# Decay rows and the diagonal of V from GpSimd to DVE, and a later, denser spreading of the big weights

## The chip, the cores and the metric

The kernel runs as one program on 8 cores of one Trainium2 chip (two dies, cores 0 to 3 and 4 to 7). Each core works on its own 4 of the 32 sequences, and the cores exchange nothing. The metric is the device time of the slowest core in microseconds (us). In the text, PE is TensorE's matmul stream, ACT is ScalarE, DVE is VectorE, POOL is GpSimd and SP is the queue that issues nearly all transfers.

## The reference

Four layers are added to a stream `x` of 32 sequences, 256 steps and 256 channels, one after the other; `cond` is a vector of 256 for each sequence.

```
h_next = tanh(x_t @ Wx.T + h @ Wh.T);            x += h          # layer 0: 256 steps in sequence
a  = clip(alpha, ALPHA_LO, ALPHA_HI)                             # layer 1: 256 steps in sequence
Vz = V * (1.0 - eye(256))
ut = a * (ut - st) + (1.0 - a) * (x_t @ W.T + st @ Vz)
st = (ut - 1.0 > 0);                             x += st
x += (shared_out + routed_out) / 4               # layer 2: 2 shared and 8 routed experts, the best 2 by a router
x += (c_t * state) @ Wo + bo                     # layer 3: convolution with taps made of cond, then a linear scan over time
```

The change touches the preparation of layer 1's weights (`a`, `1 - a`, `Vz`) and that of layer 2's weights.

## The kernel before, in words

**Slots.** All four layers run interleaved in one program of 316 slots. Slot `g` does step `g` of layer 0 and step `s = g - 10` (`LAG`) of layer 1, and parts of the expert layer from slot 29 on. In this document a slot begins at the start of its tanh on ACT, L808. Each engine has its own instruction stream, written out slot by slot; an instruction that waits holds back everything behind it on its engine.

**The chain of layer 0.** PE multiplies the 12 pairs of a step (L562, tile `rnn_bank`): 8 that need only the high halves `h_split[0]`, which ACT writes in L808, and then 4 that need the low halves `h_split[1]`, which DVE makes in L1052 from ACT's exact copy (L809). The next slot's tanh follows these 4. So a late L1052 delays the next slot, and so does anything on ACT that is still running.

**The chain of layer 1.** PE adds 8 products into `spike_bank`, DVE takes the membrane (L1043) and the spikes (L1046) from it, and ahead of the next step the membrane is multiplied by the decay, on DVE (L1057) or on ACT (L800). `kept_by_dve` (L299) picks the engine for each slot out of two estimates of load, which count the pieces of that slot.

**Layer 1's weights.** All values are split into a high and a low fp16 half. POOL clips alpha to `a_row` (L1162), makes `keep_row = 64 (1 - a)` (L1163), clears V's diagonal (L1167, two blocks), makes `kept_diag` from `a_row` (L1169, two blocks) and `minus_a` (L1170, L1171). DVE scales W by `keep_row` (L904, slot 4) and V (L1069, two instructions, slot 6). POOL waits for that and adds the diagonal (L1174, two instructions). ACT and DVE then write the halves: W's in L817 (slot 5) and L907 (slot 7), V's in L820 (slot 8) and L1060 (slot 9). PE needs all of these in slot 10, where step 0 of layer 1 begins with 12 products of the inputs (L602) and 12 of V.

**The big weights.** Layer 2's weights are 14,336 columns, brought from HBM in 14 stages of 1,024 columns over 7 buffers (L539, SP queue). They are split in 56 pieces of 256 columns: ACT writes the high half (L814), and DVE the low one (L1077), except for pieces 3, 7, 11 and so on, whose low half POOL makes one slot later in two instructions (L1214, L1216). `pieces_at` (L197) puts piece `j` into slot `j + 5`, so that slots 5 to 60 have one piece each. PE waits in `weights` (L619) for the pieces that a part of the first chunk's experts reads; in slot 58 the hidden part of unit 11 needs pieces up to 53.

## Time and profile before

| | us |
|---|---|
| median of 3 runs (382.8 to 386.6) | 382.84 |
| the profiled execution's own time | 382.95 |
| its span, on the slowest core, 5 | 380.8 |
| spans of the eight cores | 377.1 to 380.8 |
| PE busy | 348.3 (91%) |
| DVE busy | 294.3 (77%) |
| ACT busy | 261.1 (69%) |
| POOL busy | 217.8 (57%) |

The span runs from the first to the last instruction of one core; the time of the execution is 2.15 us longer than the longest span. Shares of busy time are means over stages with different limits, so the rows further down are taken from single stretches. In the timeline a row gives start, duration, engine, line and operation, and in brackets how long the engine stood idle before it and what ended that. Instructions of one engine overlap a little, so that the next may start before the end of the one ahead.

### The profile page before, as it was taken

How to read it: one execution, taken by the hardware profiler on the slowest of the kernel's cores; microseconds unless marked ns; L12 is line 12 of the kernel's file. 1: busy time of each engine (PE TensorE's matmuls, PEld its weight loads, DVE VectorE, ACT ScalarE, POOL GpSimd, SP SyncE). 2: the span in 40 equal slices, each digit the busy share in tenths (PEclk: the TensorE clock that was granted, in tenths of full speed). 3: DMA queues.
4: the chain of work that ended last, by engine and by line, in shares of the span. 5: the costliest groups of instructions: out<-in, count | busy, mean ns of one | idle time of the engine just before them, and what ended most of it. 6: DMA issues, size and time to landing. Idle time of an engine off the chain costs nothing.

```text
span 380.8 us, 22428 instructions; the slowest of 8 cores (377.1 to 380.8 us)
## 1 busy us (share of the span) xinstructions
PE 348.3 (91%) x8918; PEld 333.6 (88%) x8918; DVE 294.3 (77%) x1654; ACT 261.1 (69%) x1233; POOL 217.8 (57%) x412
## 2 busy tenths in 40 slices
PE   2589989899999999999999899999999998959896
PEld 2477978799999999999999899899999997959785
DVE  3666688768656799866577699998788989997884
ACT  3554687767667677776577777886877786864814
POOL 2765557832551266438734596577545765993750
PEclk9999999999999999999999999999999999987999
DMA  8994321002000200020002000010001001000003
GB/s 185 295 300 159 114 60 32 4 5 53 11 4 4 60 3 4 7 59 6 3 3 61 3 5 4 5 59 4 4 3 61 4 5 54 8 29 4 2 2 110
DMA packets 6871, 17.13 MB, mean 45 GB/s; under 512 B 1776, under 2 KB 3056, under 8 KB 6768
## 3 DMA queue, kind: packets, MB, share of 16 engines
q1 hardware_dynamic: 6688, 15.70, 14.1%
q8 instruction: 71, 1.16, 1.2%
q14 instruction: 32, 0.26, 0.3%
q10 hardware_dynamic: 80, 0.00, 0.0%
HBM read 14.62 MB, written 1.08 MB: 41 GB/s over the span
## 4 chain that ended last, share of the span: by engine, by line
PE 68%; DVE 20%; issue 4%; ACT 3%; DMA 3%; POOL 0%; SPq 0%; DVEq 0%; ACTq 0%; POOLq 0%
PE rnn_bank L562 21%; PE hid_bank L562 20%; PE spike_bank L562 14%; PE y_bank L562 13%; DVE dve_bank L1006 4%; DVE hid_lo L1106 3%; DMA rows<-big_w 2%; DVE u_mem L1043 2%; DVE w_split L1077 2%; DVE h_split L1052 1%; DVE spikes L1046 1%; DMA small<-small_w 1%; DVE minus_kept L1057 1%; ACT h_split L808 1%; ACT minus_kept L800 0%
## 5 line engine op out<-in xcount | busy, mean ns | idle before, releaser
L562 PE MATMUL rnn_bank<-h_split,wh_split 128*128 128x40 f16 (+3 forms) x3060 | 130.8, 182 | 13.4 <-DVE h_split L1052 5.7
L562 PEld LDWEIGHTS rnn_bank<-h_split,wh_split 128*128 128x128 f16 x3060 | 109.9, 98 | 22.4 <-DVE h_split L1052 9.6
L562 PE MATMUL hid_bank<-stream_split,w_split 128*128 128x128 f16 (+1 forms) x1728 | 120.3, 215 | 4.9 <-DVE act_g L1086 4.0
L562 PEld LDWEIGHTS hid_bank<-stream_split,w_split 128*128 128x128 f16 x1728 | 93.4, 99 | 5.2 <-DVE act_g L1086 4.2
L808 ACT ACTIVATE h_split<-rnn_bank 128x8 f16<-128x8 f32 x255 | 45.1, 177 | 71.6 <-PE rnn_bank L562 69.2
L562 PE MATMUL spike_bank<-spikes,v_split 128*128 128x40 f16 (+3 forms) x2040 | 91.7, 180 | 1.0 <-DVE spikes L1046 0.9
L562 PE MATMUL y_bank<-hid_hi,w_split 128*128 128x128 f16 (+1 forms) x864 | 91.0, 215 | 1.2 <-DVE hid_lo L1106 0.8
L1043 DVE TENSOR_TENSOR u_mem<-spike_bank,minus_kept 128x8 f32<-128x8 f32 x256 | 41.7, 163 | 61.7 <-PE spike_bank L562 56.7
L1241 POOL TENSOR_TENSOR tap_sum<-tap_sum,tap_product 128x128 f32<-128x128 f32 (+2 forms) x114 | 65.3, 582 | 27.7 <-ACT tap_product L861 27.3
L1230 POOL TENSOR_TENSOR hid<-hid,gates_all 128x256 f32<-128x256 f32 (+1 forms) x72 | 58.1, 809 | 38.1 <-ACT hid L838 23.9
L562 PE MATMUL y_bank<-hid_lo,w_split 128*128 128x128 f16 (+1 forms) x432 | 75.0, 215 | 0.0
L1006 DVE SCALAR_TENSOR_TENSOR dve_bank<-stream,small,dve_bank 128x128 f32<-128x128 f32 (+2 forms) x212 | 73.4, 387 | 0.0
L562 PEld LDWEIGHTS spike_bank<-spikes,v_split 128*128 128x128 f16 x2040 | 70.5, 97 | 1.8 <-DVE spikes L1046 1.7
L562 PEld LDWEIGHTS y_bank<-hid_hi,w_split 128*128 128x128 f16 x864 | 66.4, 98 | 2.0 <-DVE hid_lo L1106 1.3
L800 ACT ACTIVATE minus_kept<-u_mem,minus_a 128x4 f32<-128x4 f32 x242 | 58.3, 291 | 14.0 <-DVE u_mem L1043 12.8
L1106 DVE TENSOR_TENSOR hid_lo<-hid,hid_hi 128x256 f16<-128x256 f32 (+1 forms) x108 | 52.2, 484 | 0.9 <-ACT hid_hi L846 0.8
L861 ACT ACTIVATE tap_product<-stream,small 128x128 f32<-128x128 f32 (+2 forms) x114 | 48.7, 434 | 0.1
L846 ACT ACTIVATE hid_hi<-hid 128x256 f16<-128x256 f32 (+1 forms) x108 | 41.9, 390 | 6.3 <-POOL hid L1230 3.4
L1052 DVE TENSOR_TENSOR h_split<-rnn_bank,h_split 128x8 f16<-128x8 f32 x255 | 39.6, 155 | 5.8 <-ACT rnn_bank L809 5.8
L809 ACT ACTIVATE rnn_bank<-rnn_bank 128x8 f32<-128x8 f32 x255 | 43.9, 172 | 0.0
L562 PEld LDWEIGHTS y_bank<-hid_lo,w_split 128*128 128x128 f16 x432 | 41.7, 98 | 0.0
L1046 DVE SCALAR_TENSOR_TENSOR spikes<-spike_bank,minus_kept 128x8 f16<-128x8 f32 x256 | 39.5, 154 | 0.0
(144 smaller groups left out, 454.8 us busy)
## 6 DMA issues: line engine op xcount, KB each, us to landing
rows<-big_w SPq DMA_DIRECT2D x14, 512.0 KB, 9.1
gates_all<-gates_scratch SPq DMA_DIRECT2D x7, 512.0 KB, 3.9
stream<-x_t SPq DMA_DIRECT2D x1, 896.0 KB, 14.0
small<-small_w SPq DMA_DIRECT2D x1, 772.0 KB, 8.6
small<-small_w SPq DMA_DIRECT2D x1, 571.0 KB, 11.3
gates_all<-gates_scratch SPq DMA_DIRECT2D x2, 256.0 KB, 3.5
out_t<-stream SPq DMA_DIRECT2D x2, 256.0 KB, 2.5
small<-small_w SPq DMA_DIRECT2D x1, 384.0 KB, 3.4
```

What stands on the lines that cost most here:

```text
L562: last = nc.tensor.matmul(out, w, v, start=first and j == 0, stop=j == len(pairs) - 1, skip_group_check=True)
L800: nc.scalar.activation(minus_kept[(s + 1) % 2][:, k, :], u_mem[:, k, :], ACT.Copy, scale=minus_a[:, k, 0:1]).then_inc(kept, 1)
L808: nc.scalar.activation(h_split[0][:, :, step(g + 1)], at, ACT.Tanh, scale=1.0 / W_SCALE).then_inc(h_hi_done, 1)
L809: nc.scalar.activation(h_exact_of(g + 1), at, ACT.Tanh, scale=1.0 / W_SCALE).then_inc(h_ready, 1)
L861: nc.scalar.activation(to[:, kd, 0:n], stream[:, kd, at:at + n], ACT.Copy, scale=taps[:, kd, k:k + 1]).then_inc(product_done, 1)
L1006: ins = nc.vector.scalar_tensor_tensor(out, window, taps[:, kd, k:k + 1], total, ALU.mult, ALU.add)
L1043: nc.vector.tensor_tensor(u_mem[:], sums, minus_kept[s % 2][:], ALU.subtract).then_inc(membrane, 1)
L1046: nc.vector.scalar_tensor_tensor(spikes[:, :, step(s)], sums, W_SCALE, minus_kept[s % 2][:], ALU.subtract, ALU.is_gt).then_inc(spiked, 1)
L1052: nc.vector.tensor_tensor(h_split[1][:, :, step(g + 1)], h_exact_of(g + 1), h_split[0][:, :, step(g + 1)], ALU.subtract).then_inc(h_lo_don ...
L1106: nc.vector.tensor_tensor(hid_lo[n % SPLITS][:, :, tokens], hid[n % HIDS][:, :, tokens], hid_hi[n % SPLITS][:, :, tokens], ALU.subtract).t ...
L1230: nc.gpsimd.tensor_tensor(hid[n % HIDS][:, :, tokens], hid[n % HIDS][:, :, tokens], gate, ALU.mult).then_inc(gated, 1)
L1241: nc.gpsimd.tensor_tensor(to, to, tap_product[a % 2][:, kd, 0:n], ALU.add).then_inc(product_added, 1)
```

## The change

DVE makes `a_row` and `keep_row` in slot 3, scales V in slot 4 (before: slot 6), scales W in slot 5 (before: 4) and adds V's diagonal in slot 6. POOL still clears the diagonal and makes `kept_diag`. The high half of W is written in slot 6 (before: 5) and its low half in slot 7 as before; V's halves are written in slots 7 and 8 (before: 8 and 9). The pieces begin in slot 7, one for each slot and two in slots 11, 19, 27, 35, 43 and 51, so that piece 55 is done in slot 56 and not in 60. Pieces 0 to 13 are one or two slots later than before, pieces 14 to 22 are where they were, and from piece 23 on each is one to four slots earlier. By the new loads `kept_by_dve` gives two decays more to DVE, those of slots 31 and 45, and leaves the others as they were.

```
-PIECES_FROM = 5
+PIECES_FROM = 7
-W_SPIKE_AT = (4, 5, 7)
-SCALE_V_AT, START_X1_AT = 6, 5
-V_AT, COND_AT, ROUTER_AT = 8, 14, 13
+KEEP_AT, SCALE_V_AT, ADD_DIAG_AT = 3, 4, 6
+W_SPIKE_AT, START_X1_AT = (5, 6, 7), 5
+V_AT, COND_AT, ROUTER_AT = 7, 14, 13
...
 def pieces_at(g):
-    return [g - PIECES_FROM] if 0 <= g - PIECES_FROM < PIECES else []
+    first, end = [at - PIECES_FROM + (at + 4) // SPIKE_STEPS - (PIECES_FROM + 4) // SPIKE_STEPS for at in (max(g, PIECES_FROM), max(g + 1, PIECES_FROM))]
+    return range(min(first, PIECES), min(end, PIECES))
...
-                    act.wait_ge(spike_prep, V_PREP)
+                    act.wait_ge(v_scaled, 2 * KD)
                     nc.scalar.activation(v_split[0][:], v_in, ACT.Copy).then_inc(v_hi_done, 1)
...
-                    dve.wait_ge(spike_prep, KEEP_PREP)
+                    dve.wait_ge(keep_made, 2)
                     ins = nc.vector.tensor_tensor(w_in, w_in, both(keep_row), ALU.mult)
...
+                if g == KEEP_AT:
+                    dve.wait_ge(spike_loaded, 16)
+                    nc.vector.tensor_scalar(a_row[:], alpha_row, A_LO, A_HI, ALU.max, ALU.min).then_inc(keep_made, 1)
+                    dve.wait_ge(keep_made, 1)
+                    nc.vector.tensor_scalar(keep_row[:], a_row[:], -W_SCALE, W_SCALE, ALU.mult, ALU.add).then_inc(keep_made, 1)
+                if g == ADD_DIAG_AT:
+                    dve.wait_ge(spike_prep, DIAG_PREP)
+                    dve.wait_ge(v_scaled, KD)
+                    for k in range(KD):
+                        own = v_in[:, k, k * P:(k + 1) * P]
+                        nc.vector.tensor_tensor(own, own, kept_diag[:, k, :], ALU.add).then_inc(v_scaled, 1)
                 if g == SCALE_V_AT:
-                    dve.wait_ge(spike_prep, KEEP_PREP + KD)
+                    dve.wait_ge(keep_made, 2)
+                    dve.wait_ge(spike_prep, OFF_DIAG_PREP)
...
-            prepared(nc.gpsimd.tensor_scalar(a_row[:], alpha_row, A_LO, A_HI, ALU.max, ALU.min))
-            prepared(nc.gpsimd.tensor_scalar(keep_row[:], a_row[:], -W_SCALE, W_SCALE, ALU.mult, ALU.add))
...
+            pool.wait_ge(keep_made, 1)
             for k, block_ in enumerate(diag_blocks):
                 prepared(nc.gpsimd.tensor_tensor(kept_diag[:, k, :], on_diag, a_row[:, block_], ALU.mult))
...
-            pool.wait_ge(v_scaled, KD)
-            for k, block_ in enumerate(diag_blocks):
-                prepared(nc.gpsimd.tensor_tensor(v_in[:, k, block_], v_in[:, k, block_], kept_diag[:, k, :], ALU.add))
```

## Rows read from the trace of the kernel before

**Rows 1.** The view of cores: span and mean granted TensorE clock of two cores.
```profile
core 4: 380.4 us, clock 0.994
core 5: 380.8 us, clock 0.991
```

**Rows 2.** Timeline of ACT, core 5, slots 4 to 11: start us, us, instruction, idle before.
```profile
11.45 0.18 ACT L808 ACTIVATE h_split<-rnn_bank 128x8 f16<-128x8 f32 x1 [0.57 <-PE rnn_bank L562]
12.27 0.18 ACT L808 ACTIVATE h_split<-rnn_bank 128x8 f16<-128x8 f32 x1 [0.57 <-PE rnn_bank L562]
13.63 0.42 ACT L814 ACTIVATE w_split<-rows 128x256 f16<-128x256 f32 x1 [1.12 <-DMA rows<-big_w]
...
14.48 0.16 ACT L808 ACTIVATE h_split<-rnn_bank 128x8 f16<-128x8 f32 x1
...
17.21 0.63 ACT L820 ACTIVATE v_split<-small 128x512 f16<-128x512 f32 x1 [0.19 <-POOL small L1174]
...
17.94 0.18 ACT L808 ACTIVATE h_split<-rnn_bank 128x8 f16<-128x8 f32 x1
...
18.80 0.18 ACT L808 ACTIVATE h_split<-rnn_bank 128x8 f16<-128x8 f32 x1 [0.30 <-PE rnn_bank L562]
...
20.62 0.18 ACT L808 ACTIVATE h_split<-rnn_bank 128x8 f16<-128x8 f32 x1 [1.27 <-PE rnn_bank L562]
```

**Rows 3.** Timeline of ACT, core 4: slots 5 and 11.
```profile
14.32 0.18 ACT L808 ACTIVATE h_split<-rnn_bank 128x8 f16<-128x8 f32 x1 [0.57 <-PE rnn_bank L562]
...
21.44 0.18 ACT L808 ACTIVATE h_split<-rnn_bank 128x8 f16<-128x8 f32 x1 [1.28 <-PE rnn_bank L562]
```

**Rows 4.** Timeline of DVE, core 5, slots 4 to 9.
```profile
11.73 0.17 DVE L1052 TENSOR_TENSOR h_split<-rnn_bank,h_split 128x8 f16<-128x8 f32 x1 [0.65 <-ACT rnn_bank L809]
11.87 0.69 DVE L904 TENSOR_TENSOR small<-small,keep_row 128x512 f32<-128x512 f32 x1
...
14.91 0.75 DVE L1069 TENSOR_TENSOR small<-small,keep_row 128x256 f32<-128x256 f32 x2
...
15.99 0.86 DVE L907 TENSOR_TENSOR w_spike_split<-small,w_spike_split 128x512 f16<-128x512 f32 x1
...
17.38 0.15 DVE L1052 TENSOR_TENSOR h_split<-rnn_bank,h_split 128x8 f16<-128x8 f32 x1
...
18.30 0.69 DVE L1060 TENSOR_TENSOR v_split<-small,v_split 128x512 f16<-128x512 f32 x1
```

**Rows 5.** Timeline of POOL, core 5, the preparation of layer 1.
```profile
10.28 1.07 POOL L1162 TENSOR_SCALAR a_row<-small 128x256 f32<-128x256 f32 x1 [2.61 <-DMA small<-small_w]
...
11.92 1.49 POOL L1167 TENSOR_TENSOR small<-small 128x128 f32<-128x128 f32 x2
13.48 0.98 POOL L1169 TENSOR_TENSOR kept_diag<-small,a_row 128x128 f32<-128x128 f32 x2
...
15.82 1.36 POOL L1174 TENSOR_TENSOR small<-small,kept_diag 128x128 f32<-128x128 f32 x2 [0.39 <-DVE small L1069]
```

**Rows 6.** Timelines of PE and DVE, core 5, slot 58.
```profile
74.37 0.34 PE L562 MATMUL hid_bank<-stream_split,w_split 128*128 128x64 f16 x6 [0.90 <-DVE w_split L1077]
...
73.86 0.41 DVE L1077 SCALAR_TENSOR_TENSOR w_split<-rows,w_split 128x256 f16<-128x256 f32 x1
```

**Rows 7.** The view of line L1077 over the whole span: ns min/median/max, first and last start.
```profile
L1077 DVE SCALAR_TENSOR_TENSOR w_split<-rows,w_split x42: 404/425/915, 14.1 to 75.6; 128x256 f16<-128x256 f32 x42
```

**Rows 8.** Timeline, core 5: a piece on DVE beside one on POOL.
```profile
32.53 0.71 POOL L1216 TENSOR_TENSOR w_split<-rows,w_split 128x256 f16<-128x256 f32 x1
...
32.62 0.90 DVE L1077 SCALAR_TENSOR_TENSOR w_split<-rows,w_split 128x256 f16<-128x256 f32 x1
```

**Rows 9.** Timeline of PE, core 5: a wait in slot 45 for the low half.
```profile
61.22 0.27 PE L562 MATMUL rnn_bank<-h_split,wh_split 128*128 128x40 f16 x4 [0.37 <-DVE h_split L1052]
```

**Rows 10.** The view of waits, core 5, 40 to 77 us: total us, times, longest.
```profile
PE rnn_bank L562 <- DVE h_split L1052: 2.7, 9, 0.5
```

**Rows 11.** Timeline of PE, core 5, slot 18.
```profile
28.67 0.37 PE L562 MATMUL spike_bank<-stream_split,w_spike_split 128*128 128x32 f16 x7 [1.27 <-issue]
```

More of the change, by code:

```diff
@@ L427, in build @@
         wx_lo_done, v_hi_done, v_lo_done = sem("wx_lo_done"), sem("v_hi_done"), sem("v_lo_done")
+        keep_made = sem("keep_made")
         u_scaled, v_scaled = sem("u_scaled"), sem("v_scaled")
@@ L493, in build @@
         both = lambda row: row[:].rearrange("p (k n) -> p k n", k=1).broadcast_to((P, KD, D))
-        KEEP_PREP = 2
-        RNN_READY, V_PREP, SPIKE_PREP = 2, 10, 13
+        OFF_DIAG_PREP, DIAG_PREP = KD, 2 * KD
+        RNN_READY, SPIKE_PREP = 2, 2 * KD + 5
         POST_COPIES = 4
@@ L1161, in _ @@
             pool.wait_ge(spike_loaded, 16)
-            prepared(nc.gpsimd.tensor_scalar(a_row[:], alpha_row, A_LO, A_HI, ALU.max, ALU.min))
-            prepared(nc.gpsimd.tensor_scalar(keep_row[:], a_row[:], -W_SCALE, W_SCALE, ALU.mult, ALU.add))
-            assert n_prep[0] == KEEP_PREP, n_prep
             diag_blocks = [slice(k * P, (k + 1) * P) for k in range(KD)]
@@ L1167, in _ @@
                 prepared(nc.gpsimd.tensor_tensor(v_in[:, k, block_], v_in[:, k, block_], off_diag, ALU.mult))
+            assert n_prep[0] == OFF_DIAG_PREP, n_prep
+            pool.wait_ge(keep_made, 1)
             for k, block_ in enumerate(diag_blocks):
                 prepared(nc.gpsimd.tensor_tensor(kept_diag[:, k, :], on_diag, a_row[:, block_], ALU.mult))
+            assert n_prep[0] == DIAG_PREP, n_prep
             prepared(nc.gpsimd.tensor_scalar(minus_a[:], alpha_col, A_LO, A_HI, ALU.max, ALU.min))
             prepared(nc.gpsimd.tensor_scalar(minus_a[:], minus_a[:], -1.0, None, ALU.mult))
-            pool.wait_ge(v_scaled, KD)
-            for k, block_ in enumerate(diag_blocks):
-                prepared(nc.gpsimd.tensor_tensor(v_in[:, k, block_], v_in[:, k, block_], kept_diag[:, k, :], ALU.add))
-            assert n_prep[0] == V_PREP, n_prep
             pool.wait_ge(u_scaled, 1)
```

## The prediction, written before the result was known

> **What bounds the kernel now.** I read the view of cores first, then the timelines of ACT, DVE and POOL over the first 20 us, then the waits from 40 to 77 us. The two longest spans are 380.4 and 380.8 us, on cores 4 and 5 [rows 1], so whatever is gained must be gained on both. The chain of layer 0 sets the pace from slot 0 on. Where nothing disturbs it, a slot lasts 0.82 us (11.45 to 12.27) in the narrow steps and 0.86 us (17.94 to 18.80) in the full ones [rows 2]. Slots 5 to 10 together last 20.62 - 12.27 = 8.35 us on core 5 [rows 2] and 21.44 - 14.32 = 7.12 us on core 4 [rows 3]. The difference is one event: ACT stood 1.12 us until stage 0 had landed at 13.6, with the tanh of slot 6 queued behind the piece [rows 2]. Undisturbed, six such slots and the 24 products of layer 1's start would take less than 7 us, so both cores lose time here. The other place is slots 31 to 60. There PE waits for the low half of `h_split` nine times, 2.7 us in all [rows 10], because DVE still has pieces and splits ahead of L1052, and once, in slot 58, 0.90 us for a piece that is made in that very slot [rows 6].
>
> **The head, slots 3 to 10.** I go through core 5, whose tanh of slot 5 starts at 12.27 [rows 2].
> - Slot 3: the weights of layer 1 have landed by 10.28 [rows 5]. `a_row` and `keep_row` are 256 columns each. Their nearest rows are V's scalings, two such in 0.75 us [rows 4]; so at most 0.75 us with the wait between them, from about 11.0 to 11.7. The next L1052 is due at 11.73, just before L904 [rows 4]. This costs nothing while DVE is idle there, and 0.75 us if it were not.
> - POOL no longer makes the rows (they held it from 10.28 to 11.9) and clears V's diagonal at once: 1.49 us [rows 5], ending at 11.8. DVE's scaling of V in slot 4 now waits for that. It follows L1052 at about 11.85 and lasts to 12.6, so the L1052 of slot 5 starts at 12.6 and the tanh of slot 6 0.56 us later (as 17.38 to 17.94 shows [rows 2, 4]), at 13.15.
> - Slot 5: layer 1's W is scaled for 0.69 us [rows 4], to about 13.55. The L1052 of slot 6 starts then instead of at 13.43; slot 7 begins at 14.1. No piece stands in slots 5 and 6, so stage 0's landing at 13.6 holds up nobody.
> - Slot 6: the diagonal is added by DVE in two instructions of 128 columns. `kept_diag` takes POOL 0.98 us [rows 5] and is there at 12.9. POOL's own additions took 1.36 us [rows 5]; on DVE each is half a scaling of V, 0.2 us. DVE is free at 14.2, before the next L1052.
> - Slot 7: piece 0 and V's high half (0.63 us [rows 2]) keep ACT until 15.15, where slot 8 begins instead of at 14.95. DVE makes W's low half (0.86 us [rows 4]) and piece 0 (0.43 us [rows 7]) until 15.5, so slot 9 begins at 16.05.
> - Slot 8: V's low half (0.69 us [rows 4]) and piece 1 keep DVE until 16.55; slot 10 begins at 17.1.
> - Slot 10: V's halves are complete at 16.3, so PE starts layer 1 without its wait. Before, the slot lasted 20.62 - 18.80 = 1.82 us [rows 2], with PE waiting for V's low half until 18.99 (18.30 + 0.69 [rows 4]); without the wait it lasts about 1.53. Slot 11 begins at 18.63.
>
> That is 6.36 us for slots 5 to 10: a gain of 2.0 us on core 5 and of 0.75 on core 4. The bounds are 0 on core 4, if POOL's clearing ends 0.5 us later and each L1052 behind it moves along, and 1.2, if DVE's backlog does not form.
>
> **The pairs of slots 11 and 19.** Both pieces are DVE's in each. One more piece is 0.34 us of DVE (a scaling of the same width adds that much within its pair [rows 4]); most of it falls into idle time before the next membrane. I take 0.15 us lost for the two together, with 0 and 1.0 as bounds.
>
> **Slot 58.** Piece 53 is done in slot 54. The wait of 0.90 us [rows 6] goes, and next in line is only the loop of tanh and low half, which was ready in that slot. The wait is one of the chain itself, so all of it counts. Gain 0.9 us.
>
> **Slots 31 to 56.** DVE has one piece less here (22 for 23), but not where it hurts most. Slot 45 loses its piece on DVE, and with it the wait of 0.37 us [rows 9]. Slots 32, 36, 40, 44 and 48 get one that POOL had; in 40, 44 and 48 DVE was idle for longer than a piece, in 32 and 36 it was not, which costs about 0.3 and 0.1. Slots 43 and 51 have two on DVE and cost 0.34 and 0.2. In slots 27 and 35 ACT alone has the pair, into idle time. The slots 57 to 60, now free, were already at the length of the loop. Net 0.5 us lost; bounds: 0.5 gained and 1.6 lost. The two decays that move from ACT to DVE are one short instruction each in slots where DVE has lost a piece; I take nothing.
>
> **Transfers.** SP's issues from stage 7 on wait for the pieces of the stage seven before. Piece 3 comes on POOL at about the same absolute time as before, and from stage 7 on a piece is more than 25 slots behind its buffer's release. I cost this at nothing; what hides it is that distance. The wait in slot 18, where PE had 1.27 us of issue with nothing to wait for [rows 11], stays in its slot.
>
> **The sum.** Core 5: 2.0 - 0.15 + 0.9 - 0.5 = 2.25 us less, 378.55. Core 4: 0.75 - 0.15 + 0.9 - 0.5 = 1.0 less, 379.4, which makes it the slowest. That is 1.4 us under the span of 380.8, and 382.95 - 1.4 = 381.55 for the profiled execution. The median of 382.84 is 0.1 lower, so I say 381.5 us.
>
> **A rule that speaks against the change.** A piece on DVE took 0.90 us beside the second instruction of POOL, of 0.71 us [rows 8], against a median of 0.425 [rows 7]; DVE waited for POOL rather than shared with it. The Trainium skill (SBUF - State Buffer, section "SBUF: two separate sides") has it that DVE with two SBUF inputs and GpSimd take a port pair in turns, the one that comes first holding it for its whole instruction. By that rule, the trace agrees, and a pair of pieces beside POOL's work is where the price is doubled; it is the third rival below, 384.6 us against the 381.5 of the sum.
>
> **The rivals.**
> - *The tight spots of DVE dissolve* (chance 0.10). If the finished rows and the earlier pieces let go of all nine waits, 2.7 us [rows 10] is gained in place of 0.5 lost: core 4 gains 0.75 - 0.15 + 0.9 + 2.7 = 4.2 us and ends at 376.2, core 5 earlier still; 376.2 + 2.15 - 0.1 is 378.3 us. Against it: most of these slots keep their piece.
> - *The head gives nothing* (0.15). POOL's first instruction ends late, DVE stands in slot 4 behind it, and the steps of slots 5 to 9 queue up as before. Core 4 gains 0.9 - 0.65 = 0.25 us and ends at 380.15; 382.2 us. For it: POOL's first instruction took 1.07 us for 256 columns [rows 5], so the first clearing may be slow too.
> - *The pairs pay the price of contention* (0.07), slower than before. In the four slots with two pieces on DVE (11, 19, 43, 51) the second costs its 0.34 us and another 0.49 (0.915 - 0.425 [rows 7]) for POOL's turn: 3.3 us in all instead of 0.7. With the head's 0.75 and slot 58's 0.9 gained and 0.5 lost beside, core 4 ends 2.15 us later, at 382.55; 384.6 us. It decides from 0.2 us of contention for each pair on: 4 times that takes core 4 past the 380.8 of now. Against it: only a few of 42 pieces took much over the median [rows 7].
> - *The change does not do what it says*: PE's wait in slot 58 could be for the code of its next block instead. The low piece ended at 74.27 and PE began at 74.37 [rows 6], which leaves no room for that; it is in the lower part of the forecast.
>
> **How the numbers follow.** The forecast has 0.68. Its own range is 379.8 to 382.8, from the bounds of the head and of slots 31 to 56. The range of 379.0 to 383.4 takes in the second rival and leaves out most of the first and the third. A difference of 1%, 3.8 us, is about what a measurement of this kernel can tell from no change. Faster by more than that takes 379.0 or less: the first rival and a little of the forecast, 0.12. Slower by more takes 386.7, the worst of the third rival: 0.03. Within 1%: 0.85.
>
> **What would show it.** In the changed kernel's timeline: slots 5 to 10 at 6.4 us on every core, with no ACT wait for a stage and no PE wait ahead of layer 1's first product; POOL's clearing starting at 10.3, DVE's scaling of V right behind it; no PE wait for a piece in slot 58, which gets 0.9 us shorter; slot 43 0.3 us longer and slot 45's wait gone. The prediction is wrong if the head stays at 7 us or if a new wait stands before the scaling of V or behind the pairs.

## The result and the profile after the change

The changed kernel takes 381.81 us (median of 22 runs, 378.36 to 384.3) against 382.86 us (22 runs) for the kernel before on the same chip; the ratio is 0.9959, with a 95% interval of 0.9939 to 0.9979. This comparison leaves out the runs in which the cores of one die ran slower, and it is not the ratio of the two medians, which is 0.9973. The forecast was 381.5 us, in a range of 379.0 to 383.4. The gain is real and small: it lies within 1%, and its interval excludes no change.

The profiled execution took 381.96 us. Its view of cores, to be read against [rows 1]:

```profile
core 3: 380.2 us, clock 0.989
core 4: 377.4 us, clock 0.994
core 5: 374.3 us, clock 0.998
core 7: 373.6 us, clock 0.999
```

The time of a run is that of its slowest core, and here the cores are 6.6 us apart; before they were 3.7 apart. Core 5 is 6.5 us shorter than in [rows 1], the slowest core 0.6. So the slowest core alone tells little of what a change did, and I compare slots: slot n is the time from its tanh (the first of the two tanh instructions of ACT) to the next one, as the median of the eight cores of one profiled execution. In the changed kernel L808 has become L810, L1052 L1054, L1077 L1091 and L1106 L1120.

| us, median of 8 cores | before | after | predicted change | measured |
|---|---|---|---|---|
| slots 5 to 10 | 7.13 (core 5: 8.35) | 6.19 (6.18) | -0.75 (core 5: -2.0) | -0.94 (-2.17) |
| slot 12 | 0.91 | 1.33 (1.32 to 2.55) | with slot 20: +0.15 | +0.42 |
| slot 18 | 2.66 | 2.22 | 0 | see below |
| slot 20 | 0.99 | 1.14 (0.99 to 1.75) | in the 0.15 | +0.15 |
| slots 31 to 56 | 28.6 | 28.9 | +0.5 | +0.4 |
| slot 58 | 2.21 | 1.17 | -0.9 | -1.04 |
| slot 244 | 1.24 | 0.88 | - | -0.36 |
| slot 250 to the end | 70.9 (70.1 to 72.9) | 69.1 (68.3 to 72.4) | - | -1.8 |

**The head.** Timeline of ACT on core 5 after the change; the rows are the tanh of layer 0 that begin slots 2 to 11:

```profile
11.30 0.18 ACT L810 ACTIVATE h_split<-rnn_bank 128x8 f16<-128x8 f32 x1 [0.57 <-PE rnn_bank L564]
12.11 0.18 ACT L810 ACTIVATE h_split<-rnn_bank 128x8 f16<-128x8 f32 x1 [0.57 <-PE rnn_bank L564]
12.93 0.18 ACT L810 ACTIVATE h_split<-rnn_bank 128x8 f16<-128x8 f32 x1 [0.57 <-PE rnn_bank L564]
13.75 0.18 ACT L810 ACTIVATE h_split<-rnn_bank 128x8 f16<-128x8 f32 x1 [0.58 <-PE rnn_bank L564]
14.77 0.18 ACT L810 ACTIVATE h_split<-rnn_bank 128x8 f16<-128x8 f32 x1 [0.77 <-PE rnn_bank L564]
15.72 0.16 ACT L810 ACTIVATE h_split<-rnn_bank 128x8 f16<-128x8 f32 x1
16.66 0.17 ACT L810 ACTIVATE h_split<-rnn_bank 128x8 f16<-128x8 f32 x1
17.59 0.18 ACT L810 ACTIVATE h_split<-rnn_bank 128x8 f16<-128x8 f32 x1 [0.37 <-PE rnn_bank L564]
18.59 0.18 ACT L810 ACTIVATE h_split<-rnn_bank 128x8 f16<-128x8 f32 x1 [0.46 <-PE rnn_bank L564]
19.93 0.18 ACT L810 ACTIVATE h_split<-rnn_bank 128x8 f16<-128x8 f32 x1 [0.79 <-PE rnn_bank L564]
```

Slots 2 to 4 last 0.82 us, the undisturbed length; slots 5 to 10 run from 13.75 to 19.93 us, which is 6.18 us. There is no wait for a stage, as the one of 1.12 us in [rows 2], and none for V's diagonal. The cost shows in the timelines of DVE and POOL on the same core:

```profile
12.48 0.28 DVE L1070 TENSOR_SCALAR a_row<-small 128x256 f32<-128x256 f32 x1
12.79 0.29 DVE L1072 TENSOR_SCALAR keep_row<-a_row 128x256 f32<-128x256 f32 x1
13.30 1.02 DVE L1083 TENSOR_TENSOR small<-small,keep_row 128x256 f32<-128x256 f32 x2
...
15.25 0.48 DVE L1078 TENSOR_TENSOR small<-small,kept_diag 128x128 f32<-128x128 f32 x2
...
12.91 1.12 POOL L1182 TENSOR_TENSOR kept_diag<-small,a_row 128x128 f32<-128x128 f32 x2 [1.92 <-DVE a_row L1070]
```

V's scaling is DVE's longest stay, 1.02 us instead of 0.75 [rows 4], beside POOL's `kept_diag`. It delays one tanh, that of slot 6 (14.77 after 13.75), by 0.2 us. It does not wait for POOL: on this core POOL had cleared V's diagonal at 10.99 us, 2.3 us before the scaling began, and stood 1.92 us until DVE had made `a_row`.

**Slot 12** has a wait that the kernel before does not. On cores 1, 3, 5 and 7 it is this one; timelines of PE and DVE, core 1:

```profile
20.05 0.32 PE L564 MATMUL rnn_bank<-h_split,wh_split 128*128 128x40 f16 x4 [0.29 <-DVE h_split L1054]
...
18.59 0.52 DVE L1059 TENSOR_TENSOR minus_kept<-u_mem,minus_a 128x8 f32<-128x8 f32 x1
19.02 0.75 DVE L1091 SCALAR_TENSOR_TENSOR w_split<-rows,w_split 128x256 f16<-128x256 f32 x2
```

The pair of pieces stands right behind a small decay that took 0.52 us instead of its usual 0.15, so that the low half L1054 starts at 19.84 and PE waits for it. On the other four cores PE waits 0.28 to 1.49 us in this slot, and no semaphore releases it ("issue"); timeline of PE, core 4, slots 12 and 18:

```profile
21.15 0.25 PE L564 MATMUL spike_bank<-spikes,v_split 128*128 128x8 f16 x4 [1.49 <-issue]
...
28.08 0.37 PE L564 MATMUL spike_bank<-stream_split,w_spike_split 128*128 128x32 f16 x7 [0.97 <-issue]
```

The second is the wait of [rows 11]; every core of the kernel before has it (0.5 to 2.0 us) and seven of the eight after the change. Slot 20, behind the pair of slot 19, depends on it: on core 3, which has no wait in slot 18, slot 20 takes 1.75 us, on core 1, which waits 0.39 us there, 1.45, and on the other six 0.99 to 1.23.

**Slots 31 to 56** exchange waits. After the change slots 38 and 46 are 0.5 us shorter (46 with the wait of [rows 9], which at 61.22 us lies in slot 46, from 60.13 on, and not in slot 45) and 42 and 55 0.4 us; slots 36, 44 and 50 are 0.6 us longer and 43 0.24. The view of waits of core 5 over 40 to 77 us, against [rows 10]:

```profile
PE rnn_bank L564 <- DVE h_split L1054: 3.3, 7, 0.8
```

Fewer waits and longer ones. What a pair beside POOL costs, the timelines of DVE and POOL in slot 43 show (core 5):

```profile
56.99 1.22 DVE L1091 SCALAR_TENSOR_TENSOR w_split<-rows,w_split 128x256 f16<-128x256 f32 x2
...
56.92 0.67 POOL L1226 TENSOR_TENSOR w_split<-rows,w_split 128x256 f16<-128x256 f32 x1
```

The same pair took 0.75 us in slot 11; here POOL had started 0.07 us earlier, and it took 1.22. The low half of slot 44 is late for it.

### The profile page after: what moved, and what is told of

It reads as the page before. It is cut to its first block, busy times and chain, and to the rows that moved or that the text cites. A ratio compares the mean times of both kernels' runs of the same rounds, so it can differ in the third digit from the quotient of the medians.

```text
span 380.2 us, 22428 instructions; the slowest of 8 cores (373.6 to 380.2 us)
## 1 busy us (share of the span) xinstructions
PE 348.9 (92%) x8918; PEld 334.6 (88%) x8918; DVE 292.6 (77%) x1660; ACT 259.9 (68%) x1229; POOL 214.1 (56%) x408
## 4 chain that ended last, share of the span: by engine, by line
PE 71%; DVE 15%; issue 4%; ACT 4%; DMA 4%; POOL 2%; SPq 0%; DVEq 0%; POOLq 0%; ACTq 0%
PE rnn_bank L564 21%; PE hid_bank L564 20%; PE spike_bank L564 14%; PE y_bank L564 13%; DVE dve_bank L1008 3%; PE hid_bank L677 2%; DVE hid_lo L1120 2%; DMA small<-small_w 2%; DVE u_mem L1045 2%; DMA gates_all<-gates_scratch 1%; DVE minus_kept L1059 1%; DVE h_split L1054 1%; DVE spikes L1048 1%; POOL hid L1240 1%; DVE w_split L1091 1%
## 5 line engine op out<-in xcount | busy, mean ns | idle before, releaser
L810 ACT ACTIVATE h_split<-rnn_bank 128x8 f16<-128x8 f32 x255 | 45.0, 176 | 72.2 <-PE rnn_bank L564 69.8
L802 ACT ACTIVATE minus_kept<-u_mem,minus_a 128x4 f32<-128x4 f32 x238 | 57.4, 291 | 14.7 <-DVE u_mem L1045 13.6
L1120 DVE TENSOR_TENSOR hid_lo<-hid,hid_hi 128x256 f16<-128x256 f32 (+1 forms) x108 | 50.4, 467 | 0.9 <-ACT hid_hi L848 0.8
L1054 DVE TENSOR_TENSOR h_split<-rnn_bank,h_split 128x8 f16<-128x8 f32 x255 | 39.6, 155 | 5.6 <-ACT rnn_bank L811 5.4
```

The lines of the kernel that those rows point to most:

```text
L802: nc.scalar.activation(minus_kept[(s + 1) % 2][:, k, :], u_mem[:, k, :], ACT.Copy, scale=minus_a[:, k, 0:1]).then_inc(kept, 1)
L810: nc.scalar.activation(h_split[0][:, :, step(g + 1)], at, ACT.Tanh, scale=1.0 / W_SCALE).then_inc(h_hi_done, 1)
L1054: nc.vector.tensor_tensor(h_split[1][:, :, step(g + 1)], h_exact_of(g + 1), h_split[0][:, :, step(g + 1)], ALU.subtract).then_inc(h_lo_don ...
L1120: nc.vector.tensor_tensor(hid_lo[n % SPLITS][:, :, tokens], hid[n % HIDS][:, :, tokens], hid_hi[n % SPLITS][:, :, tokens], ALU.subtract).t ...
```

## The experiments

Twelve kernels were run, four by four on one chip, with runs of the kernel before beside them. Ratios are to it.

**Which half gives what: the preparation alone, and the schedule alone.** The first kernel takes the changed kernel's GpSimd and DVE preparation and keeps the pieces:

```
-PIECES_FROM = 7
+PIECES_FROM = 5
...
+    return [g - PIECES_FROM] if 0 <= g - PIECES_FROM < PIECES else []
```

> The changed preparation of the decay rows and V (DVE makes the rows in slot 3, scales V in slot 4, adds the diagonal in slot 6; V is rounded in slot 7), with the old schedule of the pieces: one in each slot from 5 to 58. Theory (the prediction's): the two halves of the change add up. Slots 5 to 10 fall from 7.1 us towards 6.2 to 6.6 (a piece now also lies in slots 5 and 6 beside the scaling and the diagonal, so a little less than the changed kernel's 6.18), slots 12 and 19 stay at 0.91 us because no pair stands before them, and slot 58 keeps its 2.2 us, as the last piece still lies in it. Time about 382.0 us, ratio 0.998 (without what the last 70 us do). Rival: the pieces in slots 5 and 6 are what delayed the head, so that without their move the head stays near 7.1 us and nothing is gained; ratio 1.000. A second rival for the last 70 us (slot 250 to the end, 70.9 us before and 69.2 us after the change): if the change to the preparation caused their shortening, this kernel shows 69.2 as well; if they fall one way or the other by chance of the phase in which the engines enter them, cores will be split between about 68.3 and 72.

The second is the kernel before with the changed `PIECES_FROM` and `pieces_at`, and nothing else.

> The old preparation (GpSimd makes the decay rows and adds the diagonal, DVE scales V in slot 6, V is rounded in slot 8), with the new schedule of the pieces: one in each slot from 7 on, two in slots 11, 19 and so on. Theory: slot 58 falls from 2.2 us to 1.2 (the gain of 1.0 belongs to the schedule alone), slot 12 rises from 0.91 to about 1.3 us on the median core, slots 36, 44 and 47 to 51 rise as in the changed kernel (0.6, 0.5 and 0.7) and slots 33, 42, 46 and 55 fall by as much less; the head gives back at most a part, because GpSimd's adding of the diagonal still waits for the scaling in slot 6: 7.1 us becomes 6.6 to 7.0. Time about 382 us, ratio 0.998. Rival: it is the pieces in slots 5 and 6 that held up the scaling of V, so that moving them alone gives the head its whole 0.9 us; then the head here is 6.2 us and the preparation's move is worth nothing; ratio 0.996.

Measured, medians over the cores:

| us | before | preparation alone | schedule alone | both |
|---|---|---|---|---|
| slots 5 to 10 | 7.13 | 6.41 | 6.83 | 6.19 |
| slot 12 | 0.91 | 0.91 | 1.06 | 1.33 |
| slot 36 | 1.09 | 1.09 | 1.72 | 1.72 |
| slot 44 | 0.91 | 0.91 | 1.46 | 1.46 |
| slots 31 to 56 | 28.6 | 27.8 | 29.4 | 28.9 |
| slot 58 | 2.21 | 2.05 | 1.17 | 1.17 |
| slot 244 | 1.24 | 0.88 | 1.23 | 0.88 |
| slot 250 to the end | 70.9 | 71.6 | 69.4 | 69.1 |
| ratio | | 0.9958 (0.992 to 0.9995) | 0.9979 (0.9943 to 1.0014) | 0.9959 |

The head's gains add up: 0.72 and 0.30 make 1.02, near the 0.94 of both, against the rival that one of them would give the whole. In the schedule alone ACT still waited for GpSimd to add the diagonal, core 5:

```profile
16.90 0.63 ACT L821 ACTIVATE v_split<-small 128x512 f16<-128x512 f32 x1 [0.59 <-POOL small L1175]
```

Slot 58 belongs to the schedule, and so do slots 36, 38, 42 to 44, 46 and 50. But over slots 31 to 56 the schedule alone costs 0.8 us and the preparation alone gives 0.7, of which slots 53 and 55 have 0.24 and 0.20; why the preparation shortens slots so far behind it is not shown. Slot 244, of which no theory spoke, follows the preparation. The last 70 us follow neither: on the cores of the kernel with the preparation alone they take from 69.0 to 72.8 us, which is the second rival of that expectation.

**One piece moved.** The kernel before with piece 53, the last that slot 58 needs, a slot earlier:

```
+    if g in (57, 58):
+        return [52, 53] if g == 57 else []
```

> The kernel before, with one piece moved: slot 57 takes pieces 52 and 53, slot 58 none. Theory (the prediction's for slot 58): the wait of TensorE for DVE's w_split in slot 58 is the last piece coming late, so slot 58 falls from 2.2 us to 1.2 or 1.3, at most 0.3 of it coming back in slot 57 or behind; everything else stays; ratio 0.9975, 381.9 us. Rival: the wait in slot 58 is the first fetch of the code that follows the loop, and only shows under the name of the last semaphore; then slot 58 stays at 2.2 us here (and the 1.0 us that the changed kernel gained there would have come from something else); ratio 1.000.

Half of it: at the median slot 58 fell to 1.60 us and slot 57 rose from 0.87 to 1.12, a net 0.36. On cores 1 and 7 slot 58 took 2.40 us, where PE waited 1.33 us for a piece that POOL makes. Ratio 0.998 (0.9949 to 1.0011). Timeline of PE, core 0, in slot 58:

```profile
74.40 0.34 PE L564 MATMUL hid_bank<-stream_split,w_split 128*128 128x64 f16 x6 [0.40 <-DVE w_split L1079]
```

The wait is for a piece and answers to the piece's place, 0.90 us in [rows 6] and 0.40 here; so it was not a fetch of code. A piece needs more than one slot of lead.

**The pair moved away from slot 11.** The changed kernel with

```
+    if 11 <= g <= 20:
+        return [g - 7] if g < 20 else [13, 14, 15]
```

> The changed kernel with one piece in each of the slots 11 to 19 and three in slot 20, so that no pair stands in slots 11 and 19. Theory A (the pair is what delays): the wait of TensorE for DVE's h_split in slot 12 is the backlog of DVE's pair in slot 11, and slot 12 falls from 1.33 us on the median core to 0.91 on all; the three pieces of slot 20 cost 0.5 to 1.0 us in slots 20 and 21. Theory B (the issue wait is what delays): on the cores that show an issue wait in slot 12 (0.3 to 1.5 us) TensorE waits for its own instructions to be fetched, at a fixed place in its stream of instructions and under the load of the large weights; then slot 12 keeps its 0.9 to 2.5 us on those cores, and only the 0.3 us of cores 1 and 3 goes. Since fewer matmul instructions stand ahead of slot 12 (one piece less), B also allows the wait to move by a slot. Time by A 381.9 (the pair's gain given back in slot 20), by B 382.2.

Slot 12 takes 0.98 us on six cores and 1.25 on two, slot 20 no more than in the changed kernel (1.05). Ratio 0.9945 (0.9905 to 0.9986). The part of 0.34 us that every core has in slot 12 is the pair's (theory A). Slot 12 does not fall to the 0.91 of theory A, though no PE wait is left on the six cores; the decay ahead of the piece still takes 0.52 us there. The issue waits are another thing: two cores still have one, and the kernel with the preparation alone, which has no pair, has one of 1.32 us on one core and a shorter one on another. A price of 0.5 us or more for the three pieces did not show.

**The last 70 us.** Six profiles were there by now, and they show two events behind slot 254. TensorE waits for `act_g` of the last chunk, 2.5 us on 31 cores and 4.0 on 17 (the expectation below counts 32 and 16). And the granted clock falls behind that wait, or does not. Core 3 of the changed kernel has both, core 0 neither; rows of PE, then the view by windows (busy us of each engine, then the granted clock, the DMA share and GB/s):

```profile
340.70 0.52 PE L564 MATMUL hid_bank<-stream_split,w_split 128*128 128x64 f16 x12 [4.04 <-DVE act_g L1100]
...
335.00:340.00 5.00, 1.66 (x46) 1.53 (x42) 5.00 (x17) 3.46 (x12) 5.00 (x10) 1.00 0.16 53
340.00:345.00 5.00, 4.30 (x71) 4.30 (x72) 4.68 (x19) 1.46 (x5) 2.60 (x6) 0.66 0.02 5
...
355.00:360.00 5.00, 3.68 (x49) 3.21 (x46) 3.85 (x12) 4.23 (x8) 2.57 (x5) 0.83 0.00 0
```

```profile
336.99 0.52 PE L564 MATMUL hid_bank<-stream_split,w_split 128*128 128x64 f16 x12 [2.48 <-DVE act_g L1100]
...
335.00:340.00 5.00, 3.01 (x78) 2.95 (x78) 5.00 (x21) 3.70 (x14) 5.00 (x11) 1.00 0.22 44
340.00:345.00 5.00, 4.74 (x131) 4.65 (x128) 4.92 (x19) 2.96 (x13) 2.89 (x7) 1.00 0.02 3
```

A mean of 0.66 over 5 us means that the clock was at 1.2 GHz, the lower of its two levels, for a good part of them. That TensorE falls to this level when it idles is also what the Trainium skill says (TensorE: Matmul & The Clock Gate, "Part 1: The HAM clock gate"). The 0.66 behind the wait of 4.04 us agrees; by that rule, filling the wait should keep the clock. The experiment puts matmuls with an unused result into the wait:

```
+            def hold_clock():
+                for _ in range(44):
+                    nc.tensor.matmul(rnn_bank[0][:, 0:P], w_split[0][:, 0:P], w_split[0][:, P:2 * P], start=True, stop=True, skip_group_check=True)
...
+                    if n == UNITS * (CHUNKS - 1) + 1 and job == 1:
+                        hold_clock()
```

> The changed kernel with 44 matmuls of 128 columns added to TensorE ahead of its wait for act_g in the last chunk (about 27 us after slot 254); they write an accumulation bank that is no longer read, and their result is not used. Nothing else changes. In six profiles so far this wait lasts 2.5 us on 32 cores and 4.0 us on 16; within 2 us behind it the granted clock fell to half for some 5 us (0.50 to 0.78 over the 5 us stretch) on 35 of the 48, and a core's stretch from slot 250 to the end was 68.2 to 68.7 us without the fall and with a short wait, 69.3 to 70.0 with the fall, up to 72.9 with both and a second fall. Theory (idle TensorE lets the clock fall): with the wait of 2.5 us filled no core shows the fall, the stretch is 68.2 to 68.7 us on the cores with the short wait and about 70 on those whose wait is 4.0 (1.5 us of it unfilled), and the slowest core and so the time gain 1.5 us or more against the changed kernel: 380.2 us, ratio to the kernel before 0.991. Rival (the fall is not set off by the wait, it only comes at the same place): the fall stays on about three cores in four and the time is that of the changed kernel, or 0.1 us more for the added work; ratio 0.9955.

> The kernel before with the same 44 matmuls added ahead of the wait for act_g in the last chunk (result not used), nothing else changed. Theory (idle TensorE lets the clock fall, on all eight cores in the profile of before): no core falls there, the stretch from slot 250 to the end is 68.6 to 70.4 us instead of 70.1 to 72.9, and the time falls by about 1.5 us, ratio 0.996. If this equals the changed kernel's ratio (0.9959), the change under study is worth as much as the filling of one wait, and the two should add up in the kernel that has both. Rival: the fall stays, ratio 1.000.

In the changed kernel: 378.81 us (5 runs, 378.66 to 380.61), ratio 0.9885 (0.9853 to 0.9917). In the kernel before: 382.0 us, ratio 0.9952 (0.9924 to 0.9979). None of the 16 cores falls behind this wait any more; core 7 of the kernel before does so 16 us later. Core 4 of the changed kernel with the matmuls, the same two windows:

```profile
335.00:340.00 5.00, 3.40 (x68) 3.23 (x65) 5.00 (x20) 2.78 (x10) 5.00 (x10) 1.00 0.36 57
340.00:345.00 5.00, 5.00 (x128) 4.99 (x125) 5.00 (x21) 2.77 (x11) 2.07 (x6) 1.00 0.01 3
```

Over all kernels of the study (64 cores without and 48 with the matmuls) the stretch from slot 250 to the end sorts by these events:

| wait for act_g | clock falls behind it | cores | median, us |
|---|---|---|---|
| 2.5 us | no | 15 | 68.5 |
| 2.5 us | yes | 20 | 70.1 |
| 4.0 us | yes | 29 | 72.1 |
| filled | no | 27 | 68.3 |
| 4.0 us, 2.5 of it filled | no | 21 | 70.0 |

The fall costs about 1.6 us (68.5 to 70.1), and against the filled cores, where it was kept away on purpose, 1.8 and 2.1 us (70.1 for 68.3, 72.1 for 70.0). It came on 49 of the 64 unfilled cores and behind this wait on none of the 48 others: the idle time sets it off, and filling it takes it away. Which cores fall varies with the execution: 8 in the profile before, 4 after, 7 with the preparation alone, 4 with the schedule alone. The 1.8 us of this stretch are therefore not the change's.

**The large transfers issued later.** Next the issue waits of slots 12 and 18. They fall into the time in which the weights load, and instructions come by DMA too: the page of the changed kernel's profile shows a queue of them beside the data (queue, packets, MB, share of 16 engines). The page does not say whose they are; further down the times of the packets do.

```profile
q1 hardware_dynamic: 6688, 15.70, 14.0%
q8 instruction: 71, 1.16, 1.3%
```

The kernel holds stages back (and splits the transfer of the rest of the input, whose far part is issued ahead of stage 7):

```
+PACED = {4: 10, 5: 14, 6: 19}
...
+                if j in PACED:
+                    sp.wait_ge(h_hi_done, PACED[j])
```

> The changed kernel with the large transfers issued later: SP waits for the tanh of slots 10, 14 and 19 before it issues the large weights' stages 4, 5 and 6, and the rest of the input is split, its far part issued behind stage 6. The same bytes move, and nothing is left out. Theory (TensorE's issue waits in slots 12 and 18 are its own instructions coming late, behind the large transfers on the same 16 DMA engines): in slots 10 to 20 the DMA share falls from 1.0 well below it, slot 18 falls from 2.2 to 2.7 us to 0.9 to 1.3, and the issue waits in slot 12 (0.3 to 1.5 us on five cores of the changed kernel) go, which leaves 1.22 us there for the pair; in all 1.3 to 1.8 us less up to slot 20, ratio 0.992, if no stage comes too late for its pieces behind it. Rival (the issue waits have another cause than the load of the DMA engines): slots 12 and 18 stay, ratio 0.9955 or worse. A third way: the later stages come late, a DVE wait for rows appears in slots 31 to 45, and the gain is given back there.

> Both edits: the later issue of the large transfers and the 44 added matmuls in the last chunk (result not used). Theory: the two gains lie in different parts of the span (before slot 20, behind slot 254), nothing between them absorbs either, and they add up: 1.5 us each against the changed kernel, about 378.7 us, ratio to the kernel before 0.988. Rival: one of the two gives nothing, ratio 0.991 to 0.992.

Ratios 1.0007 (0.9981 to 1.0033) and 0.9957 (0.9924 to 0.9989): nothing gained, some lost. The issue wait of slot 18 is gone on all 16 cores (slot 18: 1.25 us), that of slot 12 on all but one; on core 4 the DMA share of 18 to 22 us is 0.53 instead of 1.02. With the wait of slot 18 gone, slot 20 takes 1.74 or 1.75 us on all 16 cores: the pair's price there, 0.7 us, had been hidden by it. New issue waits came in slots 29, 32 and 36; in sum 2.0 to 2.2 us a core instead of 1.2 to 1.3. PE and windows of core 4:

```profile
40.35 0.32 PE L569 MATMUL spike_bank<-spikes,v_split 128*128 128x40 f16 x4 [0.93 <-issue]
45.59 0.33 PE L569 MATMUL rnn_bank<-h_split,wh_split 128*128 128x40 f16 x7 [0.35 <-issue]
50.31 0.50 PE L569 MATMUL rnn_bank<-h_split,wh_split 128*128 128x40 f16 x5 [0.62 <-issue]
...
30.00:34.00 4.00, 3.76 (x79) 3.09 (x80) 2.92 (x24) 2.11 (x12) 2.08 (x4) 1.00 0.99 325
38.00:42.00 4.00, 3.07 (x65) 2.78 (x64) 1.62 (x12) 1.17 (x8) 1.28 (x2) 1.00 1.00 338
```

The backlog of the held stages fills the DMA engines from 30 to 42 us, where the changed kernel has a share of 0.4 to 0.6 (0.58 in 30 to 34 us, 0.54 in 38 to 42) and no issue wait.

**Every stage at its own slot**, so that no backlog forms, and with the 44 matmuls:

```
+PACED = {j: 4 * j - 7 for j in range(4, 14)}
```

with the far part of the input behind the last stage.

> The changed kernel with the 44 matmuls in the last chunk (result not used) and with every stage of the large weights from the fifth on issued at its own slot, one every four slots from slot 9 to 45, the far part of the input behind the last stage. In the kernel with the paced start TensorE's issue waits left slots 12 and 18 and came back in slots 29, 32 and 36 (2.2 us a core in all), where the stages held back until slot 19 filled the DMA engines again (share 0.99 to 1.01 in 30 to 42 us, against 0.43 to 0.58 in the changed kernel). Theory (these waits come with full DMA engines, wherever that is): with a share near 0.5 from slot 11 to the end of the load there are no issue waits in slots 12 to 40; slot 18 takes 1.25 us, slot 20 1.74 (DVE), slots 21 to 33 what they take in the changed kernel; 0.6 to 0.9 us less than the changed kernel with the same 44 matmuls, ratio 0.986 to 0.987. Rival (the waits are one sum that is paid somewhere in any case): they come back in other slots, sum per core 1.2 to 2 us, ratio 0.9885 to 0.991.

> As the kernel before this one in the list, with the pairs of pieces taken out of slots 11 and 19 (one piece each in slots 11 to 19, three in slot 20). Theory: slot 12 takes 0.98 us instead of 1.32 and slot 20 1.05 to 1.3 instead of 1.74, since DVE's backlog of the pair is what TensorE waits for there; 0.8 us less in all, ratio 0.984 to 0.985. Rival: the three pieces of slot 20 keep slots 20 and 21 as long as the pair did, and only the 0.34 us of slot 12 is gained.

Both are slower: 388.94 us, ratio 1.0118 (1.007 to 1.0165), and 388.39 us, 1.0114 (1.0066 to 1.0162). The kernel with the matmuls alone took 378.81. Up to slot 30 the theory holds (slots 11 to 30 take 22.4 us against 23.0, and 21.6 with the pairs moved). Then two things go wrong. Issue waits come back in slots 36 and 40, about 0.75 and 0.37 us a core, though the DMA share is 0.43 over 38 to 42 us and 0.46 over 26 to 30 us (core 4). And slots 47 to 50 take 13.1 us instead of 5.1. The timeline of SP and the view of waits of POOL, core 4, show why:

```profile
57.92 0.33 SPq L544 DMA_DIRECT2D rows<-big_w  x1
58.30 0.55 SPq L545 DMA_DIRECT2D stream<-x_t  x1
58.89 0.61 SPq L550 DMA_DIRECT2D gates_scratch<-gates  x1
66.89 0.33 SPq L553 DMA_DIRECT2D gates_all<-gates_scratch  x1
...
POOL hid L1251 <- DMA gates_all<-gates_scratch: 12.9, 1, 12.9
```

The first chunk's gates stand on the same queue behind the last stage and the input; they left 4.2 us later than in the changed kernel (54.68) and had six of the input's eight blocks, 768 KB, ahead of them. An issue wait of 1.1 to 4.2 us in slot 49 on every core is a part of the 8 us. I had costed the waits that I added on SP without what is queued behind them.

**What ends the issue waits.** The records of the packets in these same traces answer this. In the 14 kernels of the study, the kernel before and the changed one included, TensorE has 182 issue waits of more than 0.25 us in slots 10 to 58. Count its instructions in order, weight loads, matmuls and those of its sequencer: 179 of the waits stand behind the 443rd, the 699th, the 955th and so on, always 256 apart. The other three stand in slot 58, where the kernel before waits for a piece. Every one of the 179 ends 1.15 to 1.65 us after a packet of the instruction queue, 16,384 bytes, has landed; of TensorE's waits for DVE's low half only 43 of 454 fall into that distance. On core 4 of the changed kernel the packets start at 18.71 and 25.80 us and land at 19.66 and 26.72; the waits end at 21.15 and 28.08. The view of DMA queues over 18.7 to 18.8 and 25.7 to 25.9 us has these two packets, and the view by windows of the kernel with every stage at its own slot, core 4, has the stretch before its packet of 46.98 us, which the wait of slot 36 followed:

```profile
q8 instruction: 1, 0.02, 59.4%
...
q8 instruction: 1, 0.02, 28.8%
...
46.50:47.00 0.50, 0.47 (x19) 0.37 (x16) 0.50 (x5) 0.50 (x4) 0.09 (x1) 1.00 0.96 377
```

So TensorE waits there for the next 256 of its own instructions. What the data transfers do is put the packet off. Take the packets for slots 10 to 58 of all cores. Where the DMA share in the 2 us before a packet was under 0.1, it started 212 instructions ahead of the place where it was needed (median of 398 packets), and 5 waits followed. Where the share was 0.9 or more, it started 97 instructions ahead, and 117 waits followed on 239 packets. Of 77 packets that started less than 60 instructions ahead all were waited for, of 815 that started 160 or more ahead none. That is why means over 4 us misled me, and why two of the three waits of the kernel with held stages seemed to lie where no data was moving: the packet behind the wait at 50.31 us started at 47.93, and from 46 to 48 us the share was 0.83.

**The two gains together**, without touching the transfers:

> The changed kernel with the 44 matmuls in the last chunk (result not used) and the pairs taken out of slots 11 and 19 (one piece each in slots 11 to 19, three in slot 20), the transfers as they were. Theory: the sum of the two edits measured one by one: 0.34 us in slot 12 beside the 378.8 us of the kernel with the matmuls alone, ratio 0.987 to 0.988; the issue waits of slot 18 stay at 0.6 to 1.7 us. Rival: the issue waits take up what the pair leaves, ratio 0.9885 to 0.9895.

379.2 us (378.21 to 379.57, 4 runs), ratio 0.986 (0.9812 to 0.9907). Slot 12 takes 0.98 us at the median, but slot 18 rose to 2.53. The interval covers the ratio of the matmuls alone, 0.9885; the two are not told apart. Both beat the changed kernel.

**Slot 244.** The last experiment lengthens GpSimd's stream by four small instructions, as many as the change took out:

```
+            for _ in range(4):
+                prepared(nc.gpsimd.tensor_scalar(minus_a[:], minus_a[:], 1.0, None, ALU.mult))
```

> The changed kernel with four more small instructions on GpSimd in its preparation (the column minus_a multiplied by 1.0), so that GpSimd's stream has as many instructions as that of the kernel before again; what is computed stays. In every core of every profile with the old preparation slot 244 lasts 1.24 us and GpSimd starts the gated hid 0.49 us ahead of the slot's tanh, just before DVE's hid_lo, which then takes 1.06 us; in every core with the new preparation the slot lasts 0.88 us, GpSimd starts 0.20 us ahead and hid_lo takes 0.42. Theory (a pause at a fixed place in GpSimd's stream of instructions, which four instructions fewer move by some hundredths of the work): with the stream's length restored slot 244 is 1.24 us again on all eight cores. Rival (something in the preparation's timing, or DVE's stream, which has gained 4 instructions, decides it): slot 244 stays at 0.88 us.

Slot 244 is 1.23 to 1.24 us again on all eight cores of the one execution (382.13 us). Timelines of POOL and DVE, core 0: before, after, and with the four instructions.

```profile
299.19 0.85 POOL L1230 TENSOR_TENSOR hid<-hid,gates_all 128x256 f32<-128x256 f32 x1 [1.14 <-ACT hid L838]
299.27 1.06 DVE L1106 TENSOR_TENSOR hid_lo<-hid,hid_hi 128x256 f16<-128x256 f32 x1
```

```profile
296.94 0.92 POOL L1240 TENSOR_TENSOR hid<-hid,gates_all 128x256 f32<-128x256 f32 x1 [1.42 <-ACT hid L840]
296.72 0.42 DVE L1120 TENSOR_TENSOR hid_lo<-hid,hid_hi 128x256 f16<-128x256 f32 x1
```

```profile
297.43 0.86 POOL L1242 TENSOR_TENSOR hid<-hid,gates_all 128x256 f32<-128x256 f32 x1 [1.14 <-ACT hid L840]
297.50 1.06 DVE L1120 TENSOR_TENSOR hid_lo<-hid,hid_hi 128x256 f16<-128x256 f32 x1
```

Where POOL starts first, DVE's instruction ends only after POOL's and the next low half is late; where DVE starts first, it takes 0.42 us. Four instructions at 15 us decide who is first at 297 us, on every core. That POOL's start is put off by 0.29 us at a fixed place of its stream of instructions is the theory that predicted this; what happens at that place the trace does not show.

## Why the prediction was right, and where it was not

The time was right, and the sum behind it partly for another reason than I gave. I took the two slowest cores of one execution, 4 and 5, and followed them, and called core 4 the slowest after the change; it was core 3. What makes a core the slowest is to a good part decided behind slot 250. Core 5, whose granted clock was 0.52 in 340 to 345 us before, gained 6.5 us, of which 4.5 lie there; core 3, which had the short wait before, had the long one and the fall after the change.

- **Head** (6.36 us predicted, 6.19 measured; on core 5 8.35 to 6.18). The size held, and so did the main mechanism: no wait for the stage and none for V's halves (PE's 0.30 us in slot 10 is gone on every core). One link did not: V's scaling was to wait for POOL's clearing, which took 0.99 us for the 1.49 that I gave it and was over 2.3 us earlier. Also V's scaling was undersized, 0.75 us for 1.02, and slot 10 oversized, 1.53 for 1.34.
- **Slot 58** (-0.9, measured -1.04). Right; moving the piece alone showed the cause, and no block of TensorE's instructions begins in this slot.
- **Pairs of slots 11 and 19** (0.15). The mis-sized term: 0.42 and 0.15 us on the median core. In slot 12, 0.34 us is the pair; the other 0.07 stays when the pair is gone and the decay of 0.52 us is left, and the issue waits of four cores come on top. In slot 20 the pair costs 0.7 us, most of which the issue wait of slot 18 hid. I had assumed DVE idle before the next membrane; the decay just ahead of the pair took 0.52 us for 0.15, beside POOL. The prediction named a new wait behind the pairs as a sign against it, and that sign is there.
- **Slots 31 to 56** (+0.5, measured +0.4). The sum came out, with luck: the schedule alone cost 0.8, and the preparation alone, to which I gave nothing here, took 0.7 off. The count of pieces was wrong too: in these slots DVE has 21 for 19 and not 22 for 23. Of the places, slot 43 got 0.24 us longer (I said 0.34) and the wait of [rows 9] went; but slots 36, 44 and 50 lost 0.6 each where I had said 0.1 for the first and nothing for the others, slots 32 and 51 lost nothing where I had said 0.3 and 0.2, and slots 38, 42 and 55 gained what I had not counted; 38 and 42 are among the slots where DVE lost its piece. The price of contention, my third rival, is real: 0.47 us on the pair of slot 43 (1.22 for 0.75), where I had given 0.49 a pair. It did not decide, since slots freed of a piece gave as much back.
- **Slot 18** (stays). Its wait stays in every kernel whose transfers are unchanged, as forecast, and is the wait for TensorE's own instructions. 2.22 against 2.66 us is within its spread over the cores, 1.2 to 3.5.
- **Missed:** slot 244, -0.36 us, real and from the preparation; and the last 70 us, -1.8 at the median of one execution, chance.

At the median core the parts of the change add up to -0.94 + 0.42 + 0.15 + 0.4 - 1.04 - 0.36 = -1.4 us; the measured ratio means -1.6 (0.0041 x 382.86), the two medians -1.05.

Open: why the preparation shortens slots 53 and 55, why the wait for `act_g` is 2.5 or 4.0 us, and why the clock falls behind some of the waits of 2.5 us and not behind others.

## What to carry to other kernels

When the time is that of the slowest of eight cores, compare the same stretch over all cores before crediting a change: here a chance event of 1.6 us at the end outweighed each part of it. An idle wait of TensorE in the middle of dense work can cost its length and most of it again in clock behind it, and filling it with matmuls nobody reads was worth as much as the whole change or more (1.8 us in the kernel before, with an interval of 0.8 to 2.9, and 2.8 in the changed one). A wait with no releaser is worth a look at the packets of the instruction queue, one by one and not as a mean share. Work brought forward on an engine in order needs the instruction ahead of it checked for contention, and a wait added to a queue needs everything behind it counted.

## What the runs showed of the hardware that I had not expected

- The granted clock fell after a wait of 2.5 us on 20 of 35 cores and after 4.0 us on 29 of 29, and on none of 48 when the wait was filled to 1.6 us or nothing.
- The wait itself is 2.5 or 4.0 us, nothing between, on cores that run the same code.
- Four small GpSimd instructions more or less in the first 15 us shift slot 244 between 1.24 and 0.88 us on all eight cores. By the Trainium skill (SBUF - State Buffer, section "SBUF: two separate sides") the first of DVE and GpSimd to come holds the shared port pair for its whole instruction, when DVE reads two inputs from SBUF as here; the trace agrees, with 1.06 us against 0.42 for the same `hid_lo`.
- TensorE's instructions come in packets of 16,384 bytes, one for every 256 of them, and TensorE stood up to 2.2 us (4.2 us in the kernel whose gates came late) until 1.15 to 1.65 us after such a packet had landed. With a DMA share of 0.9 or more just before the packet, 117 of 239 were waited for; with a share under 0.1, 5 of 398.
